# Graph convolutions of an eight-core graph network: mixed rows kept in PSUM, variances by ScalarE's Square, weight rounding and TensorE's projections in another order

## The chip, the cores and the metric

The kernel runs on the eight cores of one Trainium2 chip. Each core takes 8 of the 64 graphs, and the cores exchange nothing. The metric is the device time in microseconds of the slowest core. Each core has five engines that run their own instruction queues in order: TensorE (PE, with its weight loads as PEld), VectorE (DVE), ScalarE (ACT), GpSimd (POOL) and SyncE (SP), which issues the DMAs here.

## The reference

Each graph has 128 nodes of 384 features and an adjacency matrix of 128 x 128. Four residual blocks follow one another; each normalises the rows (layer norm without gain, epsilon 1e-5), applies a relu and a graph layer, and adds the result to the rows. The first and the last block are 12-headed attentions. The second is one graph convolution, the third two convolutions in a row. That makes five passes over the graphs. A convolution of rows `h` is:

```
u = h h^T / sqrt(384);  a = softmax(u, rows);  delta = a * adj
attn = delta / (sum(delta, rows) + 1e-10)
ctx  = upper(attn) (h Wl + bl) + diag(attn) (h Ws + bs) + lower(attn) (h Wr + br)
out  = relu((ctx - mean) / sqrt(var + 1e-12) * gamma + beta)
```

## The kernel before

The passes are numbered 0 to 4. Passes 0 and 4 are attentions, passes 1 to 3 are convolutions. Each of these three passes goes over the core's 8 graphs, so there are 24 convolutions (`CONVS`), numbered `c`, one a step. Steps of the whole kernel are numbered `u`; convolution `c` is step `u = 8 + c`. The order of each engine's work is written out by hand, in one function `convolution_step` for each engine, and the engines meet in semaphores alone.

What a step does on each engine before the change:

- **TensorE**: left projection of graph `c`; transposition of its attention matrix (`transpose_attn`, L516); transposition of the next graph's rows (`transpose_g`, L529); right projection; Gram product of the next graph (`gram`, L538); own projection; mix (L546 with the left side, L548 with the right side). A projection is nine matmuls (L286 to L288), three for each third of the features, since high and low parts of rows and weights are multiplied separately. The Gram product writes the bank that the attention matrix is transposed into, so it waits until VectorE has read that (`attnT_kept`).
- **VectorE**: adds diagonal times own rows to the mix (`mix_own`, L1159), splits the attention matrix into its upper and lower part (L1114, L1115), finds the moments of the mixed rows (L1164 on), adds the biases of the left and right side (`keep_side`, L1109), centres (L1177), finds the next graph's row maximum (L1119), scales (L1185), applies the relu and keeps (L1194 in pass 2, into `hs`; L1196 otherwise, into `x`), and makes the next graph's attention rows (L1124 to L1143) with the moments of a later layer norm in between (L932 on).
- **ScalarE**: copies the next graph's transposed rows (L747) and rounds them (L748), normalises rows for a later convolution (L627), in nine steps rounds a weight matrix (`round_weight`, L639), takes the exponentials (L752, L754), copies the own rows (L761).
- **GpSimd**: power -1/2 of the mixed rows' variance (L868), split of the next graph's transposed rows (L863), in the same nine steps split of the weight matrix (`split_weight`, L830), bias of the own rows (L872), reciprocal deviation of the later layer norm (L817, L819).

The nine steps with a weight are `c` = 1, 3, 5, 9, 11, 13, 17, 18 and 19 (`SPLIT_IN_STEP`). `mix_own` of a convolution stands at the head of the next step on VectorE and waits for the own rows with their bias. In the last steps the last attention is begun: TensorE projects its queries and keys, ScalarE copies them (L657), VectorE splits its transposed rows (L963), and its first score products (L394) meet VectorE's biases (L988).

GpSimd's part of a step, which the diff leaves as it is:

```
def convolution_step(u, c):
    if c > 0:
        out_deviation(c - 1)
    if c + 1 < CONVS:
        split_gT(c + 1)
    if u in SPLIT_IN_STEP:
        split_weight(SPLIT_IN_STEP[u])
    add_own_bias(c)
    deviation_in_step(u)
```

## Time and profile before

| | us |
|---|---|
| three runs | 428.86, 430.93, 463.82 |
| their median | 430.93 |
| span of the profiled execution, slowest core | 427.4 |
| spans of its eight cores | 415.2 to 427.4 |
| TensorE busy | 380.2 (89%) |
| VectorE busy | 339.3 (79%) |
| ScalarE busy | 216.9 (51%) |
| GpSimd busy | 203.0 (48%) |

The profiled execution's own time is given by its span, from the first instruction to the last; what lies around the span shows in the runs, which are 1.5 us and more above it. The convolutions take the stretch from about 125 to 340 us. The rows further down are from the slowest core, times from the start of its span. In a timeline row the two numbers ahead of the engine are start and duration in us; a bracket at the end is the engine's idle time ahead of the row and what ended it. An instruction that is held after it was started shows a longer duration instead of idle time.

### The profile page before, as it was taken

The page shows a single profiled execution, that of the slowest core. Times are in us where ns is not written, and L with a number is a line of the kernel's source. Part 1 is how long each engine was busy: PE and PEld are TensorE (multiplying, and loading weights), DVE is VectorE, ACT ScalarE, POOL GpSimd, SP SyncE. Part 2 cuts the span into 40 slices and gives each one's busy share as a digit, 9 for nine tenths or more (in the row PEclk, how much of TensorE's full clock was granted, in tenths as well). Part 3 has the DMA queues.
Part 4 walks back from the last instruction along what each step waited for, and adds up shares of the span by engine and source line. Part 5 has one row for each costly group of instructions (what it writes and reads, how often), then busy time and mean ns, then how long its engine had stood idle before and what let it go on. Part 6 is the DMA issues. An engine that isn't in the chain of part 4 may idle for free.

```text
span 427.4 us, 7064 instructions; the slowest of 8 cores (415.2 to 427.4 us)
## 1 busy us (share of the span) xinstructions
PE 380.2 (89%) x2208; PEld 306.4 (72%) x2208; DVE 339.3 (79%) x1203; ACT 216.9 (51%) x685; POOL 203.0 (48%) x217
## 2 busy tenths in 40 slices
PE   2487999999999789799798899787998999999995
PEld 1365866666678778788796798786987786666664
DVE  3827945777888998999989999989893793757795
ACT  3243878797844232432442222343342687867781
POOL 3413185187654473654656643666441307505543
PEclk9998999999999898999989999989999999999999
DMA  7492008311000620030230012210001000001011
GB/s 200 94 157 78 2 0 121 85 56 56 4 0 0 93 57 2 0 81 32 69 79 1 2 53 59 67 28 0 1 2 33 24 1 2 1 2 39 18 39 55
DMA packets 13076, 18.08 MB, mean 42 GB/s; under 512 B 880, under 2 KB 13040, under 8 KB 13040
## 3 DMA queue, kind: packets, MB, share of 16 engines
q1 hardware_dynamic: 13040, 17.63, 17.9%
q8 instruction: 18, 0.29, 0.3%
q14 instruction: 18, 0.15, 0.1%
HBM read 16.06 MB, written 1.57 MB: 41 GB/s over the span
## 4 chain that ended last, share of the span: by engine, by line
PE 59%; DVE 24%; issue 9%; ACT 4%; DMA 2%; POOL 1%; SPq 0%; POOLq 0%; DVEq 0%
PE bank L286 13%; PE bank L287 12%; PE bank L288 12%; PE bank L394 9%; DVE mixed L1185 4%; PE bank L418 4%; DVE e_adj L1124 3%; PE bank L432 3%; PE bank L538 2%; DVE qT L1109 2%; DMA weights<-weight 2%; DVE mixed L1177 2%; ACT probs L666 1%; DVE stats L932 1%; DVE o_stats L1164 1%
## 5 line engine op out<-in xcount | busy, mean ns | idle before, releaser
L286 PE MATMUL bank<-weights_high,odd_high 128*128 128x384 f32 x240 | 94.3, 393 | 0.0
L844 POOL TENSOR_TENSOR probs<-probs,inv_kept 128x512 f32<-128x512 f32 x44 | 45.6, 1063 | 82.6 <-DVE inv_kept L1006 82.6
L287 PE MATMUL bank<-weights_low,odd_high 128*128 128x384 f32 x240 | 83.3, 347 | 0.0
L666 ACT ACTIVATE probs<-probs,neg_row_max 128x128 f32<-128x128 f32 x192 | 74.5, 393 | 8.6 <-DVE row_abs L998 8.1
L288 PE MATMUL bank<-weights_high,odd_high 128*128 128x384 f32 x216 | 75.0, 347 | 0.0
L747 ACT COPY qT<-bank 128x384 f32<-128x384 f32 x24 | 11.5, 480 | 83.7 <-PE bank L529 83.7
L286 PEld LDWEIGHTS bank<-weights_high,odd_high 128*128 128x128 f32 x240 | 46.8, 195 | 4.8 <-issue 1.8
L394 PE MATMUL bank<-kT,qT 128*128 128x512 f32 x96 | 49.3, 605 | 0.0
L988 DVE CUSTOM_DVE_ANT_0 probs<-adj,bank 128x128 f32<-128x128 f32 x192 | 43.1, 281 | 7.7 <-PE bank L394 7.5
L287 PEld LDWEIGHTS bank<-weights_low,odd_high 128*128 128x128 f32 x240 | 46.9, 195 | 3.0
L868 POOL TENSOR_TENSOR o_rstd<-o_var_eps,minus_half 128x1 f32<-128x1 f32 x24 | 20.3, 847 | 59.8 <-DVE o_var_eps L1172 59.8
L830 POOL TENSOR_TENSOR weights_low<-weights,weights_high 128x1152 fp32r<-128x1152 f32 x15 | 42.2, 2816 | 2.6 <-ACT weights_high L639 2.6
L288 PEld LDWEIGHTS bank<-weights_high,odd_high 128*128 128x128 f32 x216 | 42.6, 197 | 0.0
L872 POOL TENSOR_TENSOR own<-own,vectors 128x384 f32<-128x384 f32 x24 | 27.1, 1128 | 24.9 <-ACT own L761 24.9
L817 POOL TENSOR_TENSOR rstd<-var_eps,minus_half 128x1 f32<-128x1 f32 x32 | 17.6, 549 | 43.3 <-DVE var_eps L943 42.8
L666 ACT ACTIVATION_READ_ACCUMULATOR probs<-probs,neg_row_max 128x1 f32 x192 | 36.6, 191 | 0.0
L998 DVE TENSOR_REDUCE row_abs<-probs 128x4 f32<-128x512 f32 x48 | 31.6, 678 | 0.0
L418 PEld LDWEIGHTS bank<-consts,probs 128*128 128x128 f32 x192 | 22.1, 141 | 12.2 <-issue 8.9
L1109 DVE TENSOR_TENSOR qT<-bank,vectors 128x384 f32<-128x384 f32 x48 | 26.1, 546 | 4.1 <-PE bank L288 3.9
L657 ACT COPY kT<-bank 32x512 f32<-32x512 f32 x30 | 17.3, 578 | 23.1 <-PE bank L288 22.9
L418 PE MATMUL bank<-consts,probs 128*128 128x128 f32 x192 | 26.6, 274 | 2.8 <-ACT probsT L675 1.1
L932 DVE BATCH_NORM_STATS2 stats<-x 128x6 f32<-128x384 f32 x32 | 17.7, 553 | 14.2 <-DMA x<-x_in 14.2
(102 smaller groups left out, 910.0 us busy)
## 6 DMA issues: line engine op xcount, KB each, us to landing
weights<-weight SPq DMA_DIRECT2D x17, 576.0 KB, 4.9
vectors<-vector SPq DMA_DIRECT2D x19, 192.0 KB, 8.2
x<-x_in SPq DMA_DIRECT2D x8, 192.0 KB, 8.1
y_out<-x SPq DMA_DIRECT2D x8, 192.0 KB, 2.0
adj<-adj_in SPq DMA_DIRECT2D x2, 256.0 KB, 9.0
consts<-consts_in SPq DMA_DIRECT2D x1, 192.0 KB, 4.3
```

Of the source, the lines that this page charges most:

```text
L286: pe.matmul(to, left_high, right_high, start=c == 0, stop=False)
L287: pe.matmul(to, left_high, right_low, start=False, stop=False)
L288: return pe.matmul(to, left_low, right_high, start=False, stop=c == CHUNKS - 1)
L394: pe.matmul(score_bank[t % 2][:, :], qT[:, n % 2, m, a % GROUP], kT[:, m, a % GROUP], start=True, stop=True).then_inc(scores_made, 1)
L418: mm = pe.transpose(probsT_bank[t % 2][:, g * 128:(g + 1) * 128], probs[:, a % 2, m * PER_CHUNK + g], ident)
L666: ins = act.activation(probs[:, a % 2, h], probs[:, a % 2, h], ACT.Exp, scale=-1.0, bias=neg_row_max[:, a % 2, h:h + 1], accum_out=row_sum ...
L830: pool.tensor_tensor(flat(weights_low[:, s]), flat(weights[:, i % RAW]), flat(weights_high[:, s].bitcast(F32)), ALU.subtract).then_inc(wei ...
L844: pool.tensor_tensor(probs[:, a % 2, at], probs[:, a % 2, at], inv_kept[:, a % 2, at].unsqueeze(2).to_broadcast([128, PER_CHUNK, NODES]), ...
L872: pool.tensor_tensor(own[:], own[:], vector(pass_of_conv(c), 2), ALU.add).then_inc(own_kept, 1)
L988: ins = dve.tensor_tensor_reduce(out=probs[:, a % 2, h], in0=adj[:, a % GRAPHS], in1=score_bank[t % 2][:, g * NODES:(g + 1) * NODES], scal ...
L998: dve.tensor_reduce(row_abs[:, a % 2, at], probs[:, a % 2, at], AX.X, ALU.max, apply_absolute_value=True).then_inc(abs_found, 1)
L1109: dve.tensor_tensor(to[:], from_bank[:, 0:FEATURES], vector(pass_of_conv(c), v), ALU.add).then_inc(kept, 1)
```

## The change

Nothing is computed otherwise in the reference's sense; the divisor of the attention rows is carried into the epsilon of the layer norm behind it, since that norm takes a row's scale away. The parts:

- The attention rows are not divided any more (`invert_denominator`, `divide` and `find_diagonal` go). The denominator's square times 1e-12 is the epsilon (`square_denominator`). The diagonal is taken from the transposed matrix in `split_attn`.
- The exponentials are written back to the PSUM bank of the Gram product, and weighed with `adj` from there. The transposition waits for these rows.
- The mixed rows stay in PSUM, in two banks by turns (`mixed_at`); in the last three convolutions in one. `mix_own`, `centre` and `scale` read and write them there.
- The variance of the mixed rows is the sum of ScalarE's Square of (row sum - 384 x), which VectorE's `mix_own` gives as an accumulator output. The same holds for the layer norms ahead of pass 2 and pass 4 (`square_x`).
- In the pass whose result goes into `hs`, ScalarE applies the relu.
- ScalarE's `round_weight` stands behind the exponentials and `square_x`. TensorE's own and right projection change places. VectorE's order is another one. GpSimd's power is preceded by one small operation.

The core of the diff:

```
+        def mixed_at(c):
+            return (y_bank if c % 2 and c < CONVS - 3 else mix_bank)[:, 0:FEATURES]
...
             def transpose_attn(c):
-                pe.wait_ge(attn_done, c + 1)
-                pe.transpose(attnT_at, attn[:], ident).then_inc(attnT_made, 1)
+                pe.wait_ge(e_adj_done, c + 1)
+                pe.transpose(attnT_at, e_adj[:], ident).then_inc(attnT_made, 1)
...
             def mix(c):
-                if c > 0:
-                    pe.wait_ge(mix_kept, c)
+                if c == 1:
+                    pe.wait_ge(y_kept, GRAPHS)
+                elif c > 1:
+
+                    wait_conv_done(pe, c - 2 if c < CONVS - 2 else c - 1)
...
                 if c > 0:
-                    project_right(c)
+                    project_own(c)
                 if not last:
                     gram(c + 1)
                 if c > 0:
-                    project_own(c)
+                    project_right(c)
                 mix(c)
...
+            def square_out(c):
+
+                act.wait_ge(mix_kept, c + 1)
+                act.activation(out_squares, mixed_at(c), ACT.Square, bias=o_sum[:, c % 2:c % 2 + 1],
+                               scale=-float(FEATURES), accum_out=o_squares[:, c % 2:c % 2 + 1]).then_inc(o_squared, 1)
+
+            def square_x(u):
+                r = normalised_in_step(u)
+                if r is None or not by_squares(r):
+                    return
+                b = r % GRAPHS
+                wait_conv_done(act, conv_before(r))
+                act.activation(in_squares, x[:, b], ACT.Square, bias=x_sum[:, b:b + 1], scale=-float(FEATURES),
+                               accum_out=x_squares[:, b:b + 1]).then_inc(x_squared, 1)
+
+            def relu_out(c):
+                if c >= 0 and into_h(c):
+                    act.wait_ge(o_scaled, c + 1)
+                    act.activation(hs[:, c % GRAPHS], mixed_at(c), ACT.Relu).then_inc(conv_relued, 1)
+
             def convolution_step(u, c):
+                if c > 0:
+                    square_out(c - 1)
                 if c + 1 < CONVS:
                     keep_gT(c + 1)
                     if c + 2 == CONVS:
                         round_hT(2, 0)
                         round_hT(2, 1)
                     normalise_of_step(u - 1)
-                    if u in SPLIT_IN_STEP:
-                        round_weight(SPLIT_IN_STEP[u])
-                    conv_exponentials(c + 1)
                 if c + 1 == CONVS:
                     keep_k(2, 0)
                 copy_own(c)
+                relu_out(c - 1)
+                if c + 1 < CONVS:
+                    conv_exponentials(c + 1)
...
+                square_x(u)
+                if c + 1 < CONVS and u in SPLIT_IN_STEP:
+                    round_weight(SPLIT_IN_STEP[u])
+                if c + 1 == CONVS:
                     keep_k(2, 1)
                     keep_k(2, 2)
+                    square_out(c)
                     normalise_of_step(u)
...
             def out_deviation(c):
+                pool.wait_ge(o_squared, c + 1)
+                pool.tensor_scalar(o_var_eps[:], o_squares[:, c % 2:c % 2 + 1], float(FEATURES) ** -3,
+                                   denom_eps[:, c % 2:c % 2 + 1], ALU.mult, ALU.add).then_inc(o_var, 1)
                 pool.wait_ge(o_var, c + 1)
...
             def centre(c):
 
-                dve.wait_ge(o_mv, c + 1)
-                dve.scalar_tensor_tensor(out=mixed[:], in0=mixed[:], scalar=o_moments[:, 0:1],
+                dve.wait_ge(o_mean_found, c + 1)
+
+                dve.wait_ge(o_squared, c + 1)
+                dve.scalar_tensor_tensor(out=mixed_at(c), in0=mixed_at(c), scalar=o_mean[:, c % 2:c % 2 + 1],
...
             def convolution_step(u, c):
 
                 r = normalised_in_step(u)
+                if r is not None and by_squares(r):
+                    r = None
                 if c > 0:
                     mix_own(c - 1)
+                    find_out_mean(c - 1)
                 if c % GRAPHS == 0:
                     dve.wait_ge(vectors_loaded[pass_of_conv(c)], 16 * len(vectors_in[pass_of_conv(c)]))
-                split_attn(c)
-                if c > 0:
-                    start_out_moments(c - 1)
                 keep_side(c, left, left_bank, BL, left_made, left_kept)
                 if c > 0:
-                    aggregate_out_moments(c - 1)
-                    keep_out_variance(c - 1)
                     centre(c - 1)
-                keep_side(c, right, right_bank, BR, right_made, right_kept)
+                split_attn(c)
                 if c == 0:
+                    keep_side(c, right, right_bank, BR, right_made, right_kept)
                     keep_y(GRAPHS - 1)
+                if c > 0:
+                    scale(c - 1)
+                    keep_convolved(c - 1)
                 if c + 1 < CONVS:
                     conv_max(c + 1)
...
                 if c > 0:
-                    scale(c - 1)
-                if c > 0:
-                    keep_convolved(c - 1)
-                if c + 1 == CONVS:
-                    moments_in_step(u)
-                else:
+                    keep_side(c, right, right_bank, BR, right_made, right_kept)
+                if c + 1 < CONVS:
                     weigh_with_adj(c + 1)
...
-                    divide(c + 1)
-                    find_diagonal(c + 1)
```

## Rows read from the trace of the kernel before

**Rows 1.** Timeline of TensorE, one step in which it never waits.

```profile
260.07 0.27 PE L516 MATMUL bank<-consts,attn 128*128 128x128 f32 x1
...
262.07 0.83 PE L538 MATMUL bank<-qT 128*128 128x128 f32 x6
...
264.34 0.81 PE L546 MATMUL bank<-qT,attn_leftT 128*128 128x384 f32 x2
264.98 0.81 PE L548 MATMUL bank<-qT,attn_rightT 128*128 128x384 f32 x2
...
267.19 0.27 PE L516 MATMUL bank<-consts,attn 128*128 128x128 f32 x1
```

**Rows 2.** The same timeline, the transpositions of convolutions 1 and 22.

```profile
133.10 0.33 PE L516 MATMUL bank<-consts,attn 128*128 128x128 f32 x1 [0.28 <-DVE attn L1139]
...
312.43 0.27 PE L516 MATMUL bank<-consts,attn 128*128 128x128 f32 x1
```

**Rows 3.** Groups by line, 133 to 312 us: busy, mean ns | idle before, releaser.

```profile
L516 PE MATMUL bank<-consts,attn 128*128 128x128 f32 x21 | 6.6, 313 | 19.4 <-DVE attn L1139 19.4
```

**Rows 4.** Timeline of all engines, a step with a weight (convolution 9).

```profile
202.03 0.33 PE L516 MATMUL bank<-consts,attn 128*128 128x128 f32 x1 [0.21 <-DVE attn L1139]
...
204.08 1.15 ACT L639 CAST weights_high<-weights 128x1152 fp32r<-128x1152 f32 x1
...
205.90 0.37 ACT L754 ACTIVATE e<-bank,neg_max_scaled 128x128 f32<-128x128 f32 x1
206.17 0.20 ACT L754 ACTIVATION_READ_ACCUMULATOR e<-bank,neg_max_scaled 128x1 f32 x1
206.32 2.96 POOL L830 TENSOR_TENSOR weights_low<-weights,weights_high 128x1152 fp32r<-128x1152 f32 x1
...
206.80 2.69 DVE L1194 TENSOR_SCALAR hs<-mixed 128x384 f32<-128x384 f32 x1
...
209.24 1.10 POOL L872 TENSOR_TENSOR own<-own,vectors 128x384 f32<-128x384 f32 x1
...
211.69 0.33 PE L516 MATMUL bank<-consts,attn 128*128 128x128 f32 x1 [2.30 <-DVE attn L1139]
```

**Rows 5.** Busy time by stretch, behind two weight steps: PEclk is the granted clock.

```profile
161.20:165.70 4.50, 4.50 (x21) 4.50 (x22) 3.46 (x13) 1.47 (x3) 2.36 (x4) 0.62 0.00 0
179.40:183.90 4.50, 4.50 (x29) 4.49 (x30) 4.47 (x14) 2.13 (x7) 2.37 (x4) 1.00 0.00 0
```

**Rows 6.** Timeline, 164 to 166 us: a VectorE add from PSUM beside GpSimd.

```profile
164.50 1.00 POOL L863 TENSOR_TENSOR odd_high<-qT,odd_high 128x384 fp32r<-128x384 f32 x1
...
165.01 0.56 DVE L1109 TENSOR_TENSOR qT<-bank,vectors 128x384 f32<-128x384 f32 x1 [0.89 <-PE bank L288]
```

**Rows 7.** Groups by line, 133 to 312 us.

```profile
L868 POOL TENSOR_TENSOR o_rstd<-o_var_eps,minus_half 128x1 f32<-128x1 f32 x21 | 17.8, 847 | 48.1 <-DVE o_var_eps L1172 48.1
...
L1177 DVE SCALAR_TENSOR_TENSOR mixed<-mixed,o_moments,vectors 128x384 f32<-128x384 f32 x21 | 12.8, 608 | 0.0
...
L627 ACT ACTIVATE hs<-x,shift,rstd 128x384 f32<-128x384 f32 x16 | 11.5, 720 | 0.0
```

**Rows 8.** All weight splits on GpSimd: duration ns min/median/max.

```profile
L830 POOL TENSOR_TENSOR weights_low<-weights,weights_high x15: 2632/2956/2962, 34.0 to 362.2; 128x1152 fp32r<-128x1152 f32 x15
```

**Rows 9.** Timeline, step 22: the split of the last attention's transposed rows.

```profile
321.20 0.68 DVE L963 TENSOR_TENSOR hT_low<-bank,hT_high 128x512 fp32r<-128x512 f32 x1
...
321.94 0.50 PE L286 MATMUL bank<-hT_high,weights_high 128*128 128x512 f32 x1 [1.09 <-DVE hT_low L963]
```

**Rows 10.** Timeline, start of the last attention: keys, first biases, third score product.

```profile
337.33 4.72 ACT L657 COPY kT<-bank 32x512 f32<-32x512 f32 x8 [2.29 <-PE bank L288]
...
340.34 0.29 DVE L988 CUSTOM_DVE_ANT_0 probs<-adj,bank 128x128 f32<-128x128 f32 x1
...
342.47 1.02 PE L394 MATMUL bank<-kT,qT 128*128 128x512 f32 x2
```

**Rows 11.** Groups by line, whole span: ScalarE's only table load.

```profile
L627 ACT ACT_TABLE_LOAD x1 | 1.3, 1283 | 0.7 <-PEq L1296 0.7
```

More of the change, by code:

```diff
@@ L112, in build @@
         left, right = (odd_queries[:, k * FEATURES:(k + 1) * FEATURES] for k in (2, 3))
[L113 to L119 removed]
+        own = sb("own", [128, FEATURES])
+        out_squares, in_squares = (probsT[:, m].rearrange("p g n -> p (g n)")[:, 0:FEATURES] for m in range(2))
+        e_adj, attn_leftT, attn_rightT, on_diagonal = (
+            sb(name, [128, NODES]) for name in ("e_adj", "attn_leftT", "attn_rightT", "on_diagonal"))
+        neg_max, neg_max_scaled, e_sum, e_adj_sum, denom = (
+            sb(name, [128, 1]) for name in ("neg_max", "neg_max_scaled", "e_sum", "e_adj_sum", "denom"))
+        diag, denom_eps, o_sum, o_squares, o_mean = (
+            sb(name, [128, 2]) for name in ("diag", "denom_eps", "o_sum", "o_squares", "o_mean"))
         o_var_eps, o_rstd = sb("o_var_eps", [128, 1]), sb("o_rstd", [128, 1])
+        x_sum, x_squares = sb("x_sum", [128, GRAPHS]), sb("x_squares", [128, GRAPHS])
         bank = [ctx.enter_context(nc.psum_tensor(f"bank{i}", [128, 512], F32)) for i in range(8)]
@@ L270, in _ @@
                 load_weight(i + 2)
-                sp.wait_ge(conv_kept, done * GRAPHS)
+                wait_conv_done(sp, done * GRAPHS - 1)
                 load_vectors(done + 2)
@@ L689, in start_attention @@
                 if n == 3:
+                    square_x(FIRST_LATE)
                     normalise_of_step(FIRST_LATE)
@@ L753, in conv_exponentials @@
                 act.wait_ge(u_max_scaled, c + 1)
-                act.activation(e[:], u_at, ACT.Exp, bias=neg_max_scaled[:], scale=SCALE, accum_out=e_sum[:]
+                act.activation(u_at, u_at, ACT.Exp, bias=neg_max_scaled[:], scale=SCALE, accum_out=e_sum[:]
                                ).then_inc(u_exp_done, 1)
@@ L1114, in split_attn @@
                 dve.tensor_tensor(attn_leftT[:], attnT_at, later, ALU.mult)
+                dve.tensor_tensor_reduce(out=on_diagonal[:], in0=ident, in1=attnT_at, scale=1.0, scalar=0.0,
+                                         op0=ALU.mult, op1=ALU.add, accum_out=diag[:, c % 2:c % 2 + 1]
+                                         ).then_inc(diag_done, 1)
                 dve.tensor_tensor(attn_rightT[:], attnT_at, earlier, ALU.mult).then_inc(attnT_kept, 1)
@@ L1184, in scale @@
                 dve.wait_ge(o_centred, c + 1)
-                dve.scalar_tensor_tensor(out=mixed[:], in0=mixed[:], scalar=o_rstd[:],
+                dve.scalar_tensor_tensor(out=mixed_at(c), in0=mixed_at(c), scalar=o_rstd[:],
                                          in1=vector(pass_of_conv(c), BETA), op0=ALU.mult, op1=ALU.add
```

113 lines of the change are left out of this document (57 added, 56 removed).

## The prediction

> **What bounds the kernel now.** I read the page's slices and chain of waits first: in the middle half of the span, where the 24 graph convolutions run, the chain jumps between TensorE and VectorE. Then I read TensorE's own timeline there. Counted from one transposition of an attention matrix to the next, a step in which TensorE never waits takes 267.19 - 260.07 = 7.12 us: 2.00 to the Gram product (transpositions and one projection), 2.27 to the mix (Gram and a projection), 0.64 for the mix's first half, 2.21 for its second half and the next left projection [rows 1]. The 21 steps from the second convolution's transposition to the twenty-third's took 312.43 - 133.10 = 179.3 us [rows 2]; at 7.12 they would take 149.5. So 29.8 us are lost, and no more than that can be won in this stretch.
>
> Where they are lost: TensorE is idle for 19.4 us ahead of the transposition, waiting for VectorE's attention rows [rows 3]. Nearly all of it falls in the nine steps that also split a weight matrix. One such step shows how: GpSimd's split of the weights lies at 206.32 to 209.28, and a VectorE relu with both ends in SBUF, started at 206.80, ends at 209.49, after 2.69 us; the next transposition comes 2.30 us late and the step takes 211.69 - 202.03 = 9.66 [rows 4]. VectorE is held by GpSimd there. The second loss is TensorE's clock. Of nine stretches of 4.5 us behind those stalls, five show a granted clock of about 0.62, so part of each ran at 1.2 GHz, and four show 1.00 (one of each kind in [rows 5]): 4.5 x 0.38 = 1.7 us each, 8.5 in all. 19.4 + 8.5 = 27.9; the remaining 1.9 I put down to VectorE's own load in plain steps.
>
> **The change, part by part.** *Mixed rows and exponentials in PSUM.* VectorE's centring, scaling, keeping and weighing then have one SBUF input each. An operation of that kind, a PSUM bank plus a vector, ran in 0.56 us in the middle of a GpSimd operation (164.50 to 165.50) [rows 6], so I take the holding of VectorE as gone. Removing bn_stats, the reciprocal, the division and the diagonal's separate pass takes VectorE further below 7.12 us a step. In a plain step that is worth nothing: TensorE has no gap there to close.
>
> *TensorE's new order* puts the right projection directly ahead of the mix, whose second half needs the right side with its bias. A result lags TensorE's issue by 0.81 - 0.64 = 0.17 [rows 1], a handover costs 0.05 (321.88 to 321.94 [rows 9]), the add 0.56 [rows 6], another handover 0.05: 0.83, against 0.64 of the mix's first half. New stall 0.2 a step, so a plain step takes 7.3; 21 x 0.2 = 4.2.
>
> *VectorE's new order* puts the left side and the centring ahead of the split of the attention matrix, which the Gram product waits for. Instructions start some 0.08 to 0.1 before the row ahead of them ends (205.90 + 0.37 against 206.17 [rows 4]). From the transposition: left side ready to add at 0.22, add 0.56, centring 0.61 [rows 7], three 128-column operations of 0.29 [rows 10], less four overlaps of 0.08, one handover: 1.97. The Gram product comes at 2.00. It just fits, with nothing to spare. The centring also waits for ScalarE's Square; that is done at about 0.2 in a plain step, and hidden.
>
> The Trainium skill (Perfetto Trace Analysis, "Optimizing Scalar/DVE Operations") speaks against the new place: it gives VectorE about 60 ns of access overhead on SBUF and 125 on PSUM. The rows show no such difference between an add out of a bank and one out of SBUF (0.56 and 0.61 [rows 6, 7]), but none writes to PSUM. By the Trainium skill's figures the two operations on the weight steps' path would be 0.13 longer together, 1.2 us over nine steps, and the sum 440.0 instead of 438.8; I go by the rows.
>
> *The rounding of a weight moves on ScalarE* from ahead of the exponentials to the step's end. This is the term that decides. GpSimd's order is not touched: split of the transposed rows, split of the weight, bias of the own rows. So the own rows of step c wait behind a weight split that waits for the rounding, and VectorE's first instruction of the next step waits for the own rows. From the transposition of a weight step: Gram 2.00, its result 2.83 [rows 1]; VectorE still scales and keeps until 3.0 (1.92 + 0.53 + 0.56); maximum to 3.34; scaling of the maximum and two handovers, then exponentials and read-out 0.47 [rows 4] to 4.1; rounding 1.15 [rows 4] to 5.15. In six of the nine steps the squaring of x stands ahead of it: its nearest row is the normalisation, 384 columns from SBUF with two pointers, 0.72 [rows 7]; less one pointer, plus a read-out, 0.65, to 5.8. Then the weight split at the shortest that the trace has, 2.63 [rows 8], since nothing holds it now, and the bias 1.00 (the like shape in [rows 6]): own rows ready at 9.5, or 8.85 without the square. VectorE mixes 0.61, ScalarE squares (between 0.37 for 128 columns [rows 4] and 0.72; 0.65 and a read-out of 0.2, less an overlap), centring 0.53, three small ones 0.69, handovers: 2.7. The Gram product starts at 12.25 or 11.6, where a plain step has 9.3: stalls of 2.9 (six) and 2.3 (three), 24.3 us. Each is about as long as the stall it replaces. For the clock I take the falls as before, four of 1.7 (a fifth lies between consecutive weight steps, where the chain, not TensorE, sets the time): 6.8.
>
> New loss 4.2 + 24.3 + 6.8 = 35.3 against 29.8: **+5.5 us**.
>
> *Last but one step.* TensorE waits 1.09 for VectorE's split of transposed rows [rows 9]. VectorE comes to it earlier: -1.0.
>
> *End of the convolutions.* ScalarE squares the last mixed rows behind two chunks of keys, which end at 337.33 + 4.72 = 342.05 [rows 10]. With 0.85 for it, a small GpSimd operation (0.2, estimated from its shape), the power (0.85 with a wait behind VectorE [rows 7]; 0.6 taken), scaling and keeping, VectorE comes to the last attention's biases at 344.9 instead of 340.34. TensorE's third score product, at 342.47 before [rows 10], needs the first's biases: 344.9 + 0.29 + 3 x 0.21 + 0.05 = 345.9, **+3.4**. No later work on TensorE has a gap to absorb it.
>
> At nothing: relu of the second pass on ScalarE (it fits ahead of the maximum, for which ScalarE waits); SP's and TensorE's changed waits (their signals come a step early); no DMA is added or moved.
>
> **Sum.** 427.4 + 5.5 - 1.0 + 3.4 = 435.3 us of span. The median of the three runs, 430.93, lies 3.5 above the profiled span: 438.8 us, +1.8%. The measurement can tell about 2% from no change, 8.6 us, so the limit lies at 439.5.
>
> **Rivals.** *The stalls vanish (faster).* If the own rows came in time, only the 0.2 a step would stay: 427.4 - 29.8 + 4.2 - 1.0 + 3.4 = 404.2, or 407.7 as a run. For it: the hold of VectorE, which made the old stalls, is gone. Against it: to be ready when the mix ends, near 6.0, the rounding would have to begin at about 1.2, and the diff lets it begin past 4. Chance 0.16, partial forms included.
>
> *Reading and writing the same bank in one instruction is slower.* No row has it. Below, nothing; above, a second pass over the columns, 0.40 for 384 (0.56 - 0.29 is 256 columns [rows 6, 10]). It decides from 0.05 upward, since the centring sits on the path to the Gram product without slack: 0.35 in 12 plain steps, 0.8 (mixing and centring) in nine: 11.4, 450.2. Chance 0.12.
>
> *Square needs another table than Exp.* One load takes 1.28, and the kernel has one in all [rows 11]. Two a step: 0.7 beyond the cover in plain steps and 2.6 in weight steps, some 32 us: 471. Chance 0.02. The Trainium skill (ScalarE: Activation LUTs, "Table sets: the hidden batching unit") puts a switch of sets at about 2.7 us, by which it would be twice that.
>
> *The operands in PSUM don't free VectorE* (the change doesn't do what it says): it would then wait in weight steps for the same GpSimd split that it waits for anyway. 439. Chance 0.02.
>
> **Numbers.** The forecast has 0.68, of which 0.41 lies within 2% and 0.27 beyond (all of the seven isolated stalls followed by a fall: +5.1; one more in the last stall: +1.7). Faster 0.16; same 0.41 + 0.02 = 0.43; slower 0.27 + 0.12 + 0.02 = 0.41. The range leaves out the faster rival and the table: 428 to 450.
>
> **What would show it.** Plain steps of 7.3 with a gap of 0.2 between the halves of the mix; no VectorE operation stretched beside GpSimd; in nine steps the bias of the own rows directly behind the weight split, VectorE's mix right behind it, and TensorE idle 2 to 3 us ahead of the Gram product; the first biases of the last attention near 5 us behind the last score product's keys. Weight steps near 7.3 would refute the main term; mixing or centring above 0.7 us would show the second rival; more than one table load the third.

## The result, and the profile after

The changed kernel takes 440.9 us (median of 4 runs, 439.43 to 444.25) against 431.07 for the kernel before in the same session: the ratio is 1.0249, interval [1.0213, 1.0285], so it is slower by 2.5%. Some executions of any kernel here run slower at a lower granted clock; the medians below are of all runs, the ratios of the others alone. The profiled execution has a span of 439.3 us (core 7). The prediction was 438.8 with a span of 435.3.

The page of the changed kernel: span, busy time, TensorE's clock in 40 slices, and the chain of waits by engine and line.

```profile
span 439.3 us, 7057 instructions; the slowest of 8 cores (425.0 to 439.3 us)
PE 388.7 (88%) x2208; PEld 303.9 (69%) x2208; DVE 277.6 (63%) x1059; ACT 243.8 (56%) x773; POOL 201.7 (46%) x257
PEclk9996999999999999999899999897999979999999
...
PE 65%; issue 9%; POOL 9%; DVE 8%; ACT 7%; DMA 2%; SPq 0%; POOLq 0%; DVEq 0%
PE bank L311 14%; PE bank L313 13%; PE bank L312 13%; PE bank L419 8%; POOL weights_low L898 4%; PE bank L444 4%; PE bank L563 4%; PE bank L458 3%; PE bank L578 3%; PE bank L576 2%; ACT kT L687 2%; DMA weights<-weight 2%; POOL own L943 2%; ACT probsT L797 2%; DVE bank L1220 2%
```

VectorE has 62 us less to do than before (277.6 against 339.3), and the kernel is slower all the same. GpSimd, with less than half of the span busy, now stands on the chain with two lines: the weight split (L898) and the bias of the own rows (L943). The next view groups instructions by line, from the second convolution's transposition to the twenty-third's: busy us and mean ns of one, then the idle time ahead of them and what ended it.

```profile
L898 POOL TENSOR_TENSOR weights_low<-weights,weights_high 128x1152 fp32r<-128x1152 f32 x9 | 23.9, 2654 | 27.3 <-ACT weights_high L669 27.3
L563 PE MATMUL bank<-qT 128*128 128x128 f32 x126 | 20.6, 304 | 20.9 <-DVE attn_rightT L1186 20.9
L1220 DVE SCALAR_TENSOR_TENSOR bank<-own,diag,bank 128x384 f32<-128x384 f32 x22 | 13.7, 621 | 24.8 <-POOL own L943 18.4 <-PE bank L578 6.4
L1234 DVE SCALAR_TENSOR_TENSOR bank<-bank,o_mean,vectors 128x384 f32<-128x384 f32 x21 | 13.0, 621 | 1.7 <-ACT probsT L797 1.7
L1201 DVE SCALAR_TENSOR_TENSOR denom<-e_sum,e_adj_sum 128x1 f32<-128x1 f32 x21 | 11.5, 546 | 0.6
```

TensorE's 19.4 us of waits ahead of the transposition [rows 3] are gone, and 20.9 us ahead of the Gram product (L563) have come. VectorE's wide operations are no longer held: mixing and centring out of and into a bank take 621 ns on average. One line is odd, the denominator (L1201): a single column, 546 ns on average. It comes back below. A plain step and a weight step of core 7 as timeline rows (start, duration, engine; a bracket is the idle time ahead):

```profile
201.03 0.27 PE L542 MATMUL bank<-consts,e_adj 128*128 128x128 f32 x1
203.24 0.48 ACT L792 COPY own<-bank 128x384 f32<-128x384 f32 x1
205.52 1.14 ACT L669 CAST weights_high<-weights 128x1152 fp32r<-128x1152 f32 x1
206.18 0.30 PEld L578 LDWEIGHTS bank<-qT,attn_rightT 128*128 128x128 f32 x2 [0.62 <-DVE qT L1177]
206.74 2.66 POOL L898 TENSOR_TENSOR weights_low<-weights,weights_high 128x1152 fp32r<-128x1152 f32 x1 [3.12 <-ACT weights_high L669]
208.50 0.27 PE L542 MATMUL bank<-consts,e_adj 128*128 128x128 f32 x1
209.36 1.01 POOL L943 TENSOR_TENSOR own<-own,vectors 128x384 f32<-128x384 f32 x1
210.41 0.62 DVE L1220 SCALAR_TENSOR_TENSOR bank<-own,diag,bank 128x384 f32<-128x384 f32 x1 [3.69 <-POOL own L943]
213.27 1.07 PE L563 MATMUL bank<-qT 128*128 128x128 f32 x6 [2.60 <-DVE attn_rightT L1186]
```

ScalarE has copied the own rows at 203.72, and GpSimd is idle for 3.12 us until the rounding is done at 206.66. Its queue has the split ahead of the bias, so the own rows are ready at 210.37, and VectorE, TensorE behind it, stand still. From transposition to transposition a plain step is 208.50 - 201.03 = 7.47, against 7.12 in [rows 1].

At the end of the convolutions, ScalarE, VectorE and TensorE:

```profile
334.02 0.27 PE L542 MATMUL bank<-consts,e_adj 128*128 128x128 f32 x1
...
343.77 4.13 ACT L687 COPY kT<-bank 32x512 f32<-32x512 f32 x7
347.93 0.58 ACT L797 ACTIVATE probsT<-bank,o_sum 128x384 f32<-128x384 f32 x1
350.77 0.28 DVE L1056 CUSTOM_DVE_ANT_0 probs<-adj,bank 128x128 f32<-128x128 f32 x1
351.83 1.19 PE L419 MATMUL bank<-kT,qT 128*128 128x512 f32 x1 [3.34 <-DVE neg_row_max L1056]
```

The square of the last mixed rows (L797) runs behind the keys, the first biases of the last attention start at 350.77, and TensorE stands for 3.34 us ahead of its third score product, which before had no gap [rows 10]. Behind some stalls the clock falls. The busy time and the granted clock (the column behind POOL) of two such stretches of core 7, and last of the stretch behind the same stall of core 0, where it did not fall:

```profile
213.30:217.80 4.50, 4.50 (x17) 4.05 (x17) 1.20 (x4) 1.97 (x7) 2.41 (x5) 0.62 0.91 213
351.80:358.80 7.00, 6.97 (x16) 4.46 (x17) 5.38 (x29) 4.26 (x18) 1.00 (x3) 0.61 0.00 0
350.60:357.60 7.00, 6.98 (x30) 5.02 (x31) 7.00 (x46) 4.27 (x18) 1.00 (x3) 1.00 0.00 1
```

Part of each of the first two ran at 1.2 GHz: 4.5 x 0.38 = 1.7 us lost in the first, 7.0 x 0.39 = 2.7 in the second.

To compare kernels, the eight cores' timelines of TensorE are cut at its transpositions: the 21 steps (second to twenty-third transposition), the last but one (to the twenty-fourth) and the tail (to the end of the core's span). The median of the eight cores, with their range for the 21 steps.

| kernel | 21 steps | last but one | tail | time, us | ratio to before |
|---|---|---|---|---|---|
| before | 178.2 (177.0 to 180.2) | 16.1 | 98.8 | 431.07 | 1 |
| after | 185.0 (182.6 to 189.5) | 15.2 | 104.2 | 440.9 | 1.0249 |
| e1 own rows first | 164.3 (164.3 to 164.5) | 15.2 | 104.8 | 422.05 | 0.98 |
| e2 rounding early | 159.1 (159.0 to 159.2) | 15.2 | 104.2 | 415.37 | 0.9652 |
| e3 square first | 184.5 (182.6 to 186.7) | 15.2 | 99.0 | 437.75 | 1.0165 |
| e4 right side first | 201.9 (198.8 to 202.7) | 14.9 | 105.5 | 457.71 | 1.0621 |
| e5 before, own rows first | 170.9 (169.3 to 172.1) | 16.1 | 98.8 | 424.55 | 0.9894 |
| e6 before, rounding late | 176.6 (175.1 to 176.6) | 16.1 | 98.7 | 428.67 | 0.9987 |
| e7 = e2 + e3 | 159.2 (159.1 to 159.2) | 15.2 | 99.0 | 410.24 | 0.9564 |
| e8 = e1, denominator later | 162.6 (162.5 to 162.7) | 15.2 | 104.3 | 419.16 | 0.9778 |
| e9 = e7 + right side first | 155.6 (155.6 to 155.7) | 14.9 | 99.2 | 407.27 | 0.9457 |

From before to after: +6.8, -0.9 and +5.4; the first of the steps, ahead of the 21, is 0.4 shorter. That is +10.9 us, and the ratio says 10.7. Step k below is the one from transposition k to transposition k + 1, counted from 0; the stall of the weight step c falls into step c + 1.

### The profile page after: what moved, and what is told of

Same layout as the page of the kernel before. It is cut to its first block, busy times and chain, and to the rows that moved or that the text cites. A ratio compares the mean times of both kernels' runs of the same rounds, so it can differ in the third digit from the quotient of the medians.

```text
span 439.3 us, 7057 instructions; the slowest of 8 cores (425.0 to 439.3 us)
## 1 busy us (share of the span) xinstructions
PE 388.7 (88%) x2208; PEld 303.9 (69%) x2208; DVE 277.6 (63%) x1059; ACT 243.8 (56%) x773; POOL 201.7 (46%) x257
## 4 chain that ended last, share of the span: by engine, by line
PE 65%; issue 9%; POOL 9%; DVE 8%; ACT 7%; DMA 2%; SPq 0%; POOLq 0%; DVEq 0%
PE bank L311 14%; PE bank L313 13%; PE bank L312 13%; PE bank L419 8%; POOL weights_low L898 4%; PE bank L444 4%; PE bank L563 4%; PE bank L458 3%; PE bank L578 3%; PE bank L576 2%; ACT kT L687 2%; DMA weights<-weight 2%; POOL own L943 2%; ACT probsT L797 2%; DVE bank L1220 2%
## 5 line engine op out<-in xcount | busy, mean ns | idle before, releaser
L311 PE MATMUL bank<-weights_high,odd_high 128*128 128x384 f32 x240 | 93.5, 389 | 0.0
L312 PE MATMUL bank<-weights_low,odd_high 128*128 128x384 f32 x240 | 81.9, 341 | 0.0
L313 PE MATMUL bank<-weights_high,odd_high 128*128 128x384 f32 x216 | 74.1, 343 | 0.0
L797 ACT ACTIVATE probsT<-bank,o_sum 128x384 f32<-128x384 f32 x24 | 14.0, 582 | 76.3 <-DVE bank L1220 76.2
L419 PE MATMUL bank<-kT,qT 128*128 128x512 f32 x96 | 51.5, 629 | 3.3 <-DVE neg_row_max L1056 3.3
L898 POOL TENSOR_TENSOR weights_low<-weights,weights_high 128x1152 fp32r<-128x1152 f32 x15 | 39.8, 2655 | 29.9 <-ACT weights_high L669 29.9
L311 PEld LDWEIGHTS bank<-weights_high,odd_high 128*128 128x128 f32 x240 | 46.5, 194 | 4.9 <-issue 2.1
L563 PE MATMUL bank<-qT 128*128 128x128 f32 x144 | 23.2, 301 | 20.9 <-DVE attn_rightT L1186 20.9
L313 PEld LDWEIGHTS bank<-weights_high,odd_high 128*128 128x128 f32 x216 | 41.7, 193 | 0.0
L563 PEld LDWEIGHTS bank<-qT 128*128 128x128 f32 x144 | 19.3, 202 | 25.8 <-issue 25.4
L1220 DVE SCALAR_TENSOR_TENSOR bank<-own,diag,bank 128x384 f32<-128x384 f32 x24 | 14.9, 620 | 25.9 <-POOL own L943 18.4
```

The source lines that it names most:

```text
L311: pe.matmul(to, left_high, right_high, start=c == 0, stop=False)
L312: pe.matmul(to, left_high, right_low, start=False, stop=False)
L313: return pe.matmul(to, left_low, right_high, start=False, stop=c == CHUNKS - 1)
L419: pe.matmul(score_bank[t % 2][:, :], qT[:, n % 2, m, a % GROUP], kT[:, m, a % GROUP], start=True, stop=True).then_inc(scores_made, 1)
L563: mm = pe.matmul(u_at, gT[:, c % 2, k], gT[:, c % 2, k], start=k == 0, stop=k == CHUNKS - 1)
L898: pool.tensor_tensor(flat(weights_low[:, s]), flat(weights[:, i % RAW]), flat(weights_high[:, s].bitcast(F32)), ALU.subtract).then_inc(wei ...
```

## The experiments

**e1: the own rows ahead of the weight.** GpSimd's order in the changed kernel:

```diff
-                if u in SPLIT_IN_STEP:
-                    split_weight(SPLIT_IN_STEP[u])
                 add_own_bias(c)
+                if u in SPLIT_IN_STEP:
+                    split_weight(SPLIT_IN_STEP[u])
```

> The changed kernel with one line moved on GpSimd: in a convolution step the bias of the own rows comes ahead of the split of the weight instead of behind it. Theory (the own rows wait in GpSimd's queue behind a split that waits for ScalarE's late rounding): in a weight step of the changed kernel ScalarE has copied the own rows at 203.72, but their bias runs from 209.36 to 210.37, and VectorE's mix follows at 210.41. With the bias first it runs near 203.8 and VectorE's mix waits for TensorE alone. The split then ends 0.9 us behind the next transposition (209.40 against 208.50), and the inverse deviation follows at +1.7 us, just where VectorE needs it (+1.8 in a plain step). All nine weight steps fall to 7.5 us, the idle time ahead of the Gram product (20.9 us) goes, and the clock falls behind those stalls go with it (two to seven on a core, about 1.5 us each): the 21 steps take 157 to 160 us instead of 182.6 to 189.5, and the run 440.9 - 26 = 415 us (412 to 419). Rival 1 (ScalarE is the bound of a weight step: square of x and rounding hold the exponentials or the square of the next step): the stall stays at 2 to 2.6 us behind another wait, and the run stays at 438 to 442. Rival 2 (a late inverse deviation now holds the scaling, the maximum and the next attention rows): part of each stall comes back as a wait of VectorE's scaling for GpSimd, 0.5 to 1 us in each of nine steps: 420 to 425.

Measured: 422.05 us, ratio 0.98 [0.9768, 0.9833]. The swap takes 20.7 of the 185.0 us from the 21 steps, and the granted clock is 1.00 through the stretch on all eight cores. So the theory of the queue holds. But only four of the nine weight steps fell to 7.5; steps 2, 4, 14, 19 and 20 stayed at 8.7 to 8.9, and the time lies outside the theory's range, in that of rival 2. Core 1, step 1 to 2, and step 19:

```profile
140.54 2.64 POOL L898 TENSOR_TENSOR weights_low<-weights,weights_high 128x1152 fp32r<-128x1152 f32 x1 [1.63 <-ACT weights_high L669]
141.12 2.08 DVE L1201 SCALAR_TENSOR_TENSOR denom<-e_sum,e_adj_sum 128x1 f32<-128x1 f32 x1
...
273.95 2.66 POOL L898 TENSOR_TENSOR weights_low<-weights,weights_high 128x1152 fp32r<-128x1152 f32 x1 [1.96 <-ACT weights_high L669]
275.07 0.62 DVE L1234 SCALAR_TENSOR_TENSOR bank<-bank,o_mean,vectors 128x384 f32<-128x384 f32 x1
277.98 0.27 POOL L936 TENSOR_SCALAR o_var_eps<-o_squares,denom_eps 128x1 f32<-128x1 f32 x1
278.91 0.63 DVE L1242 SCALAR_TENSOR_TENSOR bank<-bank,o_rstd,vectors 128x384 f32<-128x384 f32 x1 [2.62 <-POOL o_rstd L939]
280.86 0.91 PE L578 MATMUL bank<-qT,attn_rightT 128*128 128x384 f32 x2 [1.28 <-DVE qT L1177]
```

Two different things delay these steps. In the first pair VectorE's denominator starts 0.58 us behind the split and ends with it: one column, 2.08 us. In the other rows the centring, out of and into a bank, takes its usual 0.62 us inside the split: VectorE is not held there. But GpSimd comes late to the inverse deviation, VectorE waits 2.62 us for it, and the right side queued behind comes late to the mix.

**e8: the same, with the denominator out of the split's way.** On VectorE, beside the edit of e1:

```diff
                 if c > 0:
+                    find_denominator(c)
+                    square_denominator(c)
                     scale(c - 1)
...
                     weigh_with_adj(c + 1)
-                    find_denominator(c + 1)
-                    square_denominator(c + 1)
```

> The changed kernel with the bias of the own rows ahead of the weight's split, as in the first run, and with VectorE's two one-column operations for the denominator moved from behind the weighing of the exponentials to the next step, behind its split of the attention matrix. In the first run five of the nine weight steps still took 8.75 to 8.9 us, and in one of them the denominator (one column, both inputs in SBUF) ran from 141.12 to 143.20 beside the split of the weight from 140.54 to 143.18. Theory (VectorE is still held by GpSimd's split, by an operation of one column as by one of 384, if its inputs lie in SBUF): the moved ones meet no split, the five steps fall to 7.5, the 21 steps take 157 to 158 instead of 164.4, and the run 422.05 - 6.7 = 415.3 us (414 to 416.5). Rival (those five steps wait for the late inverse deviation or for the moments of x that stand behind the denominator): they stay above 8.2 us, 418 to 422.

Measured: 419.16 us, ratio 0.9778 [0.9681, 0.9875]; the theory was half right. Steps 2, 4 and 14 fell from 8.9, 8.8 and 8.7 to 7.6, 7.5 and 7.5: those were the hold. Steps 19 and 20 stayed at 8.85, and steps 6 and 18 rose from 7.5 to 8.3. In all four VectorE waits for GpSimd's late inverse deviation, here in step 6 of core 6, behind a split that ran from 172.94 to 175.61:

```profile
175.65 0.15 DVE L1201 SCALAR_TENSOR_TENSOR denom<-e_sum,e_adj_sum 128x1 f32<-128x1 f32 x1
177.91 0.63 DVE L1242 SCALAR_TENSOR_TENSOR bank<-bank,o_rstd,vectors 128x384 f32<-128x384 f32 x1 [1.91 <-POOL o_rstd L939]
```

**e2: the rounding back in its old place.** On ScalarE:

```diff
                     normalise_of_step(u - 1)
+                    if u in SPLIT_IN_STEP:
+                        round_weight(SPLIT_IN_STEP[u])
...
                 square_x(u)
-                if c + 1 < CONVS and u in SPLIT_IN_STEP:
-                    round_weight(SPLIT_IN_STEP[u])
```

> The changed kernel with one part undone: ScalarE rounds a weight directly behind the normalisation again, ahead of the copy of the own rows, the relu and the exponentials; GpSimd's order stays. Theory (the late rounding makes the stall): in a weight step the rounding runs from about +2.1 us behind the transposition to +3.3, the split to +5.95, the own rows' bias to +7.0, and VectorE's mix comes at about +7.05 instead of +9.4 (a plain step has it at +6.25). Copies, relu and exponentials run 0.8 us later, which ends before TensorE needs the attention rows. What is left of each stall is 0.3 to 0.8 us, and the falls of the clock behind them go: 440.9 - 9 x 1.8 - 5 = 420 us (416 to 426). Rival 1 (VectorE is still held while GpSimd splits a weight, as in the kernel before): with the split back beside VectorE's adds out of the banks these are stretched to some 2.7 us, the stalls of 2.3 us come back, 438 to 443. Rival 2 (the place of the rounding is not what makes the split late, the arrival of the weight is): no change, 440.

Measured: 415.37 us, ratio 0.9652 [0.9617, 0.9687], below the range. The weight steps take 7.5 to 7.8 us, and the clock in them is 1.00 on every core. So one line of the change, moved on ScalarE, costs about 25.7 us (440.9 - 415.37 = 25.5 by the medians, 185.0 - 159.1 = 25.9 by the steps), and without it the change is a gain of 3.5%. Rival 2 falls with that. Here the split lies beside VectorE's work again. Core 3:

```profile
213.70 2.65 POOL L898 TENSOR_TENSOR weights_low<-weights,weights_high 128x1152 fp32r<-128x1152 f32 x1 [0.64 <-ACT weights_high L669]
215.04 0.56 DVE L1177 TENSOR_TENSOR qT<-bank,vectors 128x384 f32<-128x384 f32 x1 [1.30 <-PE bank L313]
215.52 0.28 DVE L1195 CUSTOM_DVE_ANT_0 e_adj<-adj,bank 128x128 f32<-128x128 f32 x1
215.84 0.53 DVE L1201 SCALAR_TENSOR_TENSOR denom<-e_sum,e_adj_sum 128x1 f32<-128x1 f32 x1
```

Two operations with a bank and an SBUF input run inside the split undisturbed (0.56 and 0.28); the denominator, both inputs in SBUF, waits until its end at 216.35. This is rival 1 refuted, by the rows that it would have shown in. The Trainium skill (SBUF — State Buffer, "Who interferes with whom") has this as a rule: a VectorE instruction with two inputs in SBUF contends with a GpSimd instruction that reads SBUF, one with at most one such input does not, unless it runs in a mode that takes both ports, which tensor_scalar can enter. The rows agree: the add of 384 columns goes on, the denominator of one column waits, and the relu of [rows 4], a tensor_scalar with one input in SBUF, was held for 2.69 us.

**e3: the last square ahead of the keys.** On ScalarE:

```diff
+                    square_out(c)
                     keep_k(2, 1)
                     keep_k(2, 2)
-                    square_out(c)
```

> The changed kernel with one line moved on ScalarE at the end of the convolutions: the square of the last mixed rows comes ahead of the last two chunks of keys instead of behind them. Theory (the square waits behind the keys, holds the last rows and with them VectorE's biases of the last attention): the square runs near 342.0 instead of 347.93, before the second chunk of keys is there (343.18), so the keys aren't later; the first biases start when the first score product is done (near 346.4) instead of at 350.77, and TensorE's 3.34 us of idle time ahead of its third score product go. The tail from the last transposition to the end, 103.2 to 105.3 us on the eight cores against 98.7 to 99.0 before, falls back to 99.0 to 99.5: 3.4 us for the wait and some 1.5 to 2 for the clock, which is granted at 0.83 in the 20 us behind that stall. Time 440.9 - 5 = 436 us (434.5 to 437.5). Rival (the tail is longer because something later is slower, the squares of x in the attention's steps among it): 3.4 or less comes off, and the tail stays above 101.

Measured: 437.75 us, ratio 1.0165 [1.0123, 1.0207], 3.6 us less by the ratios; 0.25 above the range. The tail is 99.0 to 99.1 on every core, against 98.7 to 99.0 in the kernel before, so nothing else in it is slower to speak of. The time fell by less than the tail. On the slowest core of each profiled execution (7 changed, 5 here) the tail is 6.2 us shorter, but the 21 steps take 186.0 instead of 185.0 with more falls of the clock, and the first transposition starts at 129.08 instead of 127.00; where it starts differs by 11 to 13 us between the cores of one execution, in these two and in the kernel before. On core 5 the square runs at once behind the mix, and the clock holds through the stretch:

```profile
344.25 0.62 DVE L1220 SCALAR_TENSOR_TENSOR bank<-own,diag,bank 128x384 f32<-128x384 f32 x1 [1.10 <-PE bank L578]
344.96 0.58 ACT L797 ACTIVATE probsT<-bank,o_sum 128x384 f32<-128x384 f32 x1 [1.47 <-DVE bank L1220]
346.23 4.71 ACT L687 COPY kT<-bank 32x512 f32<-32x512 f32 x8 [0.59 <-PE bank L313]
...
340.00:360.00 20.00, 19.99 (x93) 15.46 (x92) 13.68 (x67) 16.34 (x48) 3.82 (x9) 1.00 0.03 10
```

**e4: TensorE's old order.** Right projection ahead of the Gram product, own projection ahead of the mix, with the orders of VectorE and ScalarE that belong to it:

```diff
                 if c > 0:
-                    project_own(c)
+                    project_right(c)
                 if not last:
                     gram(c + 1)
                 if c > 0:
-                    project_right(c)
+                    project_own(c)
...
                 split_attn(c)
+                keep_side(c, right, right_bank, BR, right_made, right_kept)
...
-                copy_own(c)
                 relu_out(c - 1)
                 if c + 1 < CONVS:
                     conv_exponentials(c + 1)
+                copy_own(c)
```

> The changed kernel with TensorE's order undone: the right projection ahead of the Gram product and the own projection ahead of the mix, as before; VectorE adds the right side's bias behind the split of the attention matrix, and ScalarE copies the own rows behind the exponentials, both as before. Theory (the second half of the mix waits for the right side, which the projection just ahead of it makes): a plain step of 7.47 us falls to 7.1 to 7.2, since the first half of the mix lasts 0.64 again instead of 0.81 and TensorE issues the second half and what is behind it without a break; the 12 plain steps give 3 to 4.5 us. The nine weight steps are set by GpSimd's queue and not by TensorE and keep their length: 437 us (436 to 438.5). Rival (the 0.35 us are not of this order but of the new work on VectorE, or the own rows now come late in plain steps too, since they are projected last): a plain step stays at 7.4 to 7.6 us, 440 to 442.

Measured: 457.71 us, ratio 1.0621 [1.0577, 1.0666]: far above both. Plain steps do fall to 7.20 us, as the theory says. The weight steps rise to between 10.6 and 13.7. What the expectation overlooked is in ScalarE's own queue: the rounding stands behind the copy of the own rows, which now waits for the last projection of the step. Core 1:

```profile
211.08 0.27 PE L542 MATMUL bank<-consts,e_adj 128*128 128x128 f32 x1
215.64 0.48 ACT L792 COPY own<-bank 128x384 f32<-128x384 f32 x1 [0.15 <-PE bank L313]
216.62 1.15 ACT L669 CAST weights_high<-weights 128x1152 fp32r<-128x1152 f32 x1
217.85 2.65 POOL L898 TENSOR_TENSOR weights_low<-weights,weights_high 128x1152 fp32r<-128x1152 f32 x1 [4.19 <-ACT weights_high L669]
220.46 0.99 POOL L943 TENSOR_TENSOR own<-own,vectors 128x384 f32<-128x384 f32 x1
224.35 1.31 PE L563 MATMUL bank<-qT 128*128 128x128 f32 x6 [3.88 <-DVE attn_rightT L1186]
```

The rounding starts 5.54 us behind the transposition instead of 4.49 (205.52 - 201.03), the stall is 3.88 instead of 2.60, and most weight steps have a fall of the clock as well. It is the same chain with a rounding 1.1 us later.

**e6: the rounding's move alone, on the kernel before.** `round_weight` goes from ahead of the exponentials to behind `copy_own`.

> The kernel before with one part of the change alone: ScalarE rounds a weight at the end of its step, behind the exponentials and the copy of the own rows; mixed rows stay in SBUF, all other orders stay. Theory (this move alone turns the hold into a wait for the own rows of about the same length): copy of the own rows to +5.3 us, rounding to +6.5, split to +9.1, bias to +10.1, VectorE's mix and split of the attention matrix to +11.4, Gram product 2.2 us later than the +9.1 of a plain step; no wide operation of VectorE is held. Nine stalls of 2.2 us against 19.4 us of waits before, some with a fall of the clock: 428 to 438, most likely 432. Rival (the move is harmless, and the wait for the own rows in the changed kernel comes from its own order on TensorE or VectorE): the stalls vanish with the hold, 405 to 415. Rival 2 (it costs more, since the own rows are projected last here): stalls of 4 us and more, 445 to 460, as in the run with the old order on TensorE.

Measured: 428.67 us, ratio 0.9987 [0.9946, 1.0028]. The time is as expected, the mechanism mostly not: the Gram product waited in three steps only (5.0 us), and the transposition still in 16 (16.0 us). The split had moved onto other operations of VectorE that don't leave SBUF. So the move that costs 25.7 us in the changed kernel costs nothing that can be told here, where the split holds VectorE in either place. Core 6, two steps:

```profile
156.59 2.64 POOL L830 TENSOR_TENSOR weights_low<-weights,weights_high 128x1152 fp32r<-128x1152 f32 x1 [1.80 <-ACT weights_high L639]
156.86 2.45 DVE L1139 TENSOR_SCALAR attn<-e_adj,inv_denom 128x128 f32<-128x128 f32 x1
...
270.50 2.71 POOL L830 TENSOR_TENSOR weights_low<-weights,weights_high 128x1152 fp32r<-128x1152 f32 x1 [2.17 <-ACT weights_high L639]
270.73 2.63 DVE L1143 CUSTOM_DVE_ANT_0 e_adj<-attn,consts 128x128 f32<-128x128 f32 x1
```

**e5: the swap on GpSimd, on the kernel before.** The edit is that of e1.

> The kernel before (not the changed one) with the one line moved on GpSimd: the bias of the own rows ahead of the split of the weight. There the own rows are projected last, so their bias runs near +5.5 to +6.5 us behind the transposition and the split from +6.5 to +9.1 instead of +4.3 to +7.2. Theory (the old stall comes from the split lying beside VectorE's relu with both ends in SBUF, which the transposition of the same step waits behind): the split now lies beside the mix, the moments and the centring of the next step, of which only the centring has two inputs in SBUF; it would be held by 0.1 to 0.7 us, on a path with slack. Most of the 19.4 us of waits ahead of the transposition go, with the clock falls behind them: 405 to 416 us; the change of this case would then not have been needed for it. Rival 1 (another operation of VectorE is held in the new place, and its wait comes out as long): 424 to 432. Rival 2 (the own rows, not the hold, were late before too): the same gain as the theory, but with VectorE's relu still at 2.7 us.

Measured: 424.55 us, ratio 0.9894 [0.9706, 1.0082], in the range of rival 1 and not told from no change. The split moved from the relu onto the denominator:

```profile
142.30 2.67 POOL L830 TENSOR_TENSOR weights_low<-weights,weights_high 128x1152 fp32r<-128x1152 f32 x1
142.89 2.11 DVE L1130 SCALAR_TENSOR_TENSOR denom<-e_sum,e_adj_sum 128x1 f32<-128x1 f32 x1
```

In either new place the split meets a VectorE operation that it holds. Neither move takes the old kernel's median below 424 us, while the changed kernel with its rounding mended runs in 415 (e2). That the mixed rows and exponentials in PSUM make this difference fits the undisturbed rows of e1 and e2, but that part of the change was not run alone. Other places in the old kernel were not tried.

**e7: both moves on ScalarE** (the edits of e2 and e3).

> The changed kernel with two lines moved on ScalarE: the rounding of a weight back behind the normalisation, and the square of the last mixed rows ahead of the last two chunks of keys. If the two causes are separate, the gains add: the 21 steps take 159.1 us as with the first alone, the tail 99.0 as with the second alone (104.2 with the first alone): 415.4 - 5.2 = 410.2 us (409 to 412). If the clock's falls depend on the load ahead of them, the tail differs: 412 to 416.

Measured: 410.24 us, ratio 0.9564 [0.9455, 0.9672]. The two causes are separate, and the gains add. In the profiled execution the mean granted clock is 1.000 on seven of the eight cores.

**e9: with TensorE's old order as well** (the edits of e2, e3 and e4).

> The changed kernel with the two moves on ScalarE that gained 30 us together (rounding of a weight behind the normalisation, square of the last mixed rows ahead of the keys; 410.24 us, plain steps 7.5 us, weight steps 7.7) and the old order of the projections on TensorE (right ahead of the Gram product, own ahead of the mix; VectorE adds the right side's bias behind the split of the attention matrix, ScalarE copies the own rows behind the exponentials). Theory (the long weight steps of 10.6 to 13.6 us in the run with the old order alone came from the rounding standing behind the copy of the own rows, which are projected last there; the 7.2 us of its plain steps are the order's own): with the rounding early, the split ends at +6.0 us and the own rows' bias runs from +6.0 to +7.0, 0.65 later than in a plain step; so plain steps 7.2, weight steps 7.7 to 7.9, the 21 steps 156 to 157.5 instead of 159.2, and the run 410.24 - 2.5 = 407.7 us (406 to 409.5). Rival (the old order itself makes weight steps long, whatever the place of the rounding): weight steps above 9 us, 425 or more.

Measured: 407.27 us, ratio 0.9457 [0.9436, 0.9479]. Plain steps take 7.2 us, weight steps 7.5 to 7.7; the long weight steps of e4 were the rounding's place. TensorE still waits 3.1 us in all for the attention matrix from 134 us to the last convolution:

```profile
L563 PE MATMUL bank<-qT 128*128 128x128 f32 x132 | 19.9, 286 | 3.1 <-DVE attn_rightT L1186 3.1
```

This version is 5.4% faster than the kernel before.

## Why the prediction was right or wrong, point by point

- **The rounding's move decides**: shown, by e1 (undone on GpSimd's side) and e2 (on ScalarE's). The chain in the trace is the predicted one, bias directly behind the split, VectorE's mix directly behind the bias. The weight step's Gram product starts 12.24 us behind the transposition (213.27 - 201.03); 12.25 was predicted. Two small misses cancel in that: the own rows were ready 9.34 us behind it (210.37 - 201.03) for 9.5, and from there it took 2.90 for 2.75.
- **The size of the stalls**: 24.3 us predicted, six of 2.9 and three of 2.3. Measured 20.9: five of about 2.6, three of 2.0, one of 1.7, and 0.2 in a plain step. The path was right, and the plain step that it is measured against was too short: its Gram product comes at 7.47 + 2.03 = 9.50, not at 9.3. Where weight steps follow one another (17 to 19) the middle stall fell short too, 1.7 in step 19.
- **The plain step**: 7.3 predicted, 7.47 measured, so 21 x 0.35 = 7.4 instead of 4.2. The gap between the mix's halves was predicted (0.81 between their starts instead of 0.64), but the prediction let TensorE go on as if nothing had been broken: the stretch behind the second half takes 208.50 - 206.18 = 2.32 instead of 2.21 [rows 1], and the two others 0.07 more together. VectorE's new order fits ahead of the Gram product, as predicted: ready at 1.88 for 1.97 (the terms given there add up to 1.99). e4 and e9 show that the order of the projections is worth 0.27 of the 0.35 a plain step.
- **The clock**: four falls of 1.7 predicted, 6.8. By the granted clock core 7 lost 1.7 us in step 10, 1.7 in step 18 and 3.4 in step 20, 6.8 together. That the sum is exact is luck: over the cores 2 to 6 weight steps have a fall, and the loss runs from 3.4 to 11.9 us. Plain steps and stalls taken off, 185.0 - 149.5 - 7.4 - 20.9 = 7.2 us are left, nearly all of it from these falls.
- **The convolutions together**: 35.3 us of loss predicted, 35.5 measured (185.0 - 149.5). Three terms were off by +3.2, -3.4 and +0.4, and the sum is right because these cancel, which is luck. Against the kernel before it is +6.8 on the median core and +5.7 between the two profiled ones, for the 5.5 predicted.
- **Last but one step**: -1.0 predicted, -0.9 measured.
- **The end of the convolutions**: the mechanism is the predicted one, and e3 takes all but 0.2 us of it away, but the term was mis-sized: +3.4 predicted, +5.4 measured. The wait itself was nearly right (third score product 351.83 - 334.02 = 17.81 behind the last transposition, against 342.47 - 328.42 = 14.05 in [rows 10], +3.8). On cores 0 and 6 the clock stays at 1.00 behind it, and their tails are 103.3 and 103.2, +4.4; on the other six it falls, and the tails are 104.2 to 105.2. So of the 2.0 us that the term lacks, about half is the wait and what follows it, and half the clock. The forecast priced this stall at its length alone, while it counted falls behind the other stalls; it named the fall here (+1.7) only among what lies beyond it. Of the misses that do not cancel this is the largest, and with the 1.3 us of the convolutions it is why the time came out above 2%.
- **From span to time**: the prediction added 3.5 us to the span, as the runs before had it. The median is 1.6 above the profiled span here, so the time was missed by 2.1 us and the span by 4.0. The smaller miss is luck.
- **The rivals**: mixing, centring and scaling in place take 0.62 us on average where the centring in SBUF had 0.61 [rows 7], so that rival falls; with it the Trainium skill's figures (Perfetto Trace Analysis, "Optimizing Scalar/DVE Operations") of 60 and 125 ns of overhead do not show in these lengths, and the 440.0 that they gave is near the result for another reason. There is one table load, as before. That the operands in PSUM don't free VectorE is refuted for the wide operations (e2), and true of one the prediction did not list, the denominator, whose inputs stayed in SBUF. So the sign that no VectorE operation would be stretched did not come, at no cost here: the stalls end on GpSimd's bias.
- **At nothing**: relu on ScalarE, the changed waits and the DMAs left no wait of TensorE in the trace.

## What to carry to other kernels

Before an instruction is moved to the end of one engine's step, follow it into the queue of the engine that consumes it: what is queued behind the consumer waits too, here a 1 us bias that was ready 5.6 us earlier (203.72 to 209.36). An engine that is 46% busy can set the step, and the cure is an order (the ready work first, or the producer early), not less work. A new stall of TensorE is priced with what the clock may lose behind it, here up to 2 us behind one of 3.3.

## What the runs showed of the hardware

- A VectorE operation on a single column, 0.16 us by itself, took 2.08 us beside a GpSimd split, until that ended, as the wide one of [rows 4] did: the hold doesn't go by the size of the held operation. In e6 it also took a tensor-with-scalar operation, 2.45 us, whose only wide input lies in SBUF. Not every such operation is held: row statistics of 384 columns out of SBUF (L1000) took their usual 0.55 us inside the first split shown of e1, at 140.65.
- Stalls alike on all eight cores are followed by a fall of the clock on some and not on others: two of the weight steps of one core, six of another. Behind TensorE's waits of 0.8 to 1.4 us in e1 and e8 no core shows one in the 21 steps; behind 3.34 us of idle time core 7 was granted 0.61 over the next 7.0 us, and core 0, behind 3.33, 1.00. What decides between the cores was not tried.
